# Second cross attention of a two-layer decoder: Wq Wk' multiplied once ahead of the batches, passes skewed over three batches with four slots, one power for the norm scales

### What does this kernel compute?

```python
def _L1_xattn_ref(query, key, value, Wq, bq, Wk, bk, Wv, bv):
    q = jnp.einsum('bld,de->ble', query, Wq) + bq
    k = jnp.einsum('bld,de->ble', key, Wk) + bk
    v = jnp.einsum('bld,de->ble', value, Wv) + bv
    scores = jnp.einsum('bqe,bke->bqk', q, k)
    attn = jax.nn.softmax(scores, axis=-1)
    return jnp.einsum('bqk,bke->bqe', attn, v)
...
x = _layernorm(x + _L1_attn_ref(x, ...), axis=-1)
x = _layernorm(x + _L1_xattn_ref(x, ctx_512, ctx_512, ...), axis=-1)
x = _layernorm(x + _L1_ffn_ref(x, ...), axis=-1)
```

### What was edited?

The product of Wq and Wk' (with the parts that come from the two biases) is made once, ahead of the passes; the keys, their copy and their buffers go, and a batch's context is multiplied by the product directly. The passes are skewed: in pass b the engines work on the values of batch b, the scores of b+1, the transposes of b+2, the input norm of b+3, the statistics behind of b-1, the offsets of b-2 and the outputs of b-3. Tiles that live across passes have four slots, and the loop body holds four passes. The normed tokens `xn` are kept in their slot and added as the residual, and are no longer copied to `res`. The three scales of the output norm are written as powers of three linear functions of one variance, and are made by three small operations and one power.

Core of the diff (removed lines stand in the listing above):

```diff
...
+    shapes = {"bq": [P, KD], "bk": [P, KD], "bvc": [P, KD], "wqT": [P, KD, D], "wkT": [P, KD, P], "wv": [P, D + EXPERTS],
...
+    GROUP, SLOTS = 4, 4
...
-        def steps(engine, body):
...
+        FIRST, STEADY, LAST = -3, 3, B + 3
+        PASSES = (B - 3 - STEADY) // SLOTS
+
+        def steps(engine, body, first):
+            def there(b):
+                return lambda n: 0 <= b + n < B
+            for b in range(first, STEADY):
+                body(b, b % SLOTS, there(b))
+            with engine.Fori(0, PASSES) as i:
+                for n in range(SLOTS):
+                    body(i * SLOTS + (STEADY + n), (STEADY + n) % SLOTS, lambda n: True)
+            for b in range(STEADY + PASSES * SLOTS, LAST):
+                body(b, b % SLOTS, there(b))
...
         def _(pool):
...
+            def norm_in(b, s):
+                pool.wait_ge(aggr_in, b + 1)
+                pool.sem_inc(seen)
+                nc.gpsimd.tensor_scalar(var_in[:], mv_in[:, s, :, 1], 1.0, EPS, ALU.mult, ALU.add).then_inc(var_ready, 1)
+                pool.wait_ge(var_ready, b + 1)
+                nc.gpsimd.tensor_tensor(rstd_in[:, s], var_in[:], half[:, 0], ALU.pow).then_inc(rstd_ready, 1)
+
+            def scales_x5(b, s):
+                pool.wait_ge(aggr_x5, b + 1)
+                pool.sem_inc(seen)
+                for r, (scale, add) in enumerate(((1 + EPS, EPS * EPS), (1 + EPS / 4, EPS * EPS / 4), (1.0, EPS))):
+                    last = nc.gpsimd.tensor_scalar(var_x5[:, r], mv_x5[:, s, :, 1], scale, add, ALU.mult, ALU.add)
+                last.then_inc(varx_ready, 1)
+                pool.wait_ge(varx_ready, b + 1)
+                nc.gpsimd.tensor_tensor(scale_n[:, s], var_x5[:], half[:], ALU.pow).then_inc(scale_ready, 1)
+                pool.wait_ge(scale_ready, b + 1)
+                nc.gpsimd.tensor_copy(tok_scale[:, bass.ds(b * NT, NT)], scale_n[:, s, 0])
+
+            def body(b, s, there):
+                if there(3):
+                    stage_context(b + 3, (s + 3) % SLOTS, there(0) and not (isinstance(b, int) and b == 0))
+                    norm_in(b + 3, (s + 3) % SLOTS)
+                if there(-1):
+                    scales_x5(b - 1, (s - 1) % SLOTS)
...
         def _(pe):
...
-            def project_k(b):
...
+            def fold_q(b, s):
                 pe.wait_ge(ctx_ready, b + 1)
                 for m in range(KD):
+                    last = nc.tensor.matmul(kq_out[:, m], fold[:, m * P:(m + 1) * P], ctx_cur[:, s], start=True, stop=True)
                 last.then_inc(kq_done, 1)
...
+            def scores(b, s):
...
+                nc.tensor.matmul(s_out[:, :, 0:S], fold_bq_rows[:], ctx_cur[:, s].unsqueeze(1).to_broadcast([P, NT, S]),
+                                 start=False, stop=True, skip_group_check=True).then_inc(s_done, 1)
...
+            def fold_parts():
+                for k in range(KD):
+                    nc.tensor.matmul(m_out, wkT[:, k], wqT[:, k], start=k == 0, stop=k == KD - 1)
...
+            def body(b, s, there):
+                if there(0):
                     transpose_probs(b)
+                if there(1):
+                    scores(b + 1, (s + 1) % SLOTS)
+                if there(2):
+                    transpose_x(b + 2, (s + 2) % SLOTS)
+                    fold_q(b + 2, (s + 2) % SLOTS)
+                if there(0):
                     values(b)
+                if there(1):
+                    project_v(b + 1, (s + 1) % SLOTS)
...
         def _(act):
...
-            def copy_k(b):
...
             def copy_kq(b):
                 act.wait_ge(kq_done, b + 1)
+                for m in range(KD):
+                    last = nc.scalar.activation(kq[:, m, 0:S], kq_out[:, m], ACT.Identity, bias=fold_bk[:, m:m + 1])
+                last.then_inc(kq_ready, 1)
...
+            def body(b, s, there):
+                if there(0):
                     copy_pT(b)
+                if there(-3):
+                    final_apply(b - 3, (s - 3) % SLOTS)
+                if there(1):
+                    exponential(b + 1)
+                if there(2):
+                    copy_x(b + 2)
+                    copy_kq(b + 2)
+                if there(-3):
+                    x5_apply(b - 3, (s - 3) % SLOTS)
...
         def _(dve):
+            def stats_of_in(b, s):
+                for t in range(NT):
+                    last = nc.vector.bn_stats(st_in[:, t], res[:, b, t])
+                last.then_inc(stats_in, 1)
+                dve.wait_ge(stats_in, b + 1)
                 dve.sem_inc(seen)
+                for t in range(NT):
+                    last = nc.vector.bn_aggr(mv_in[:, s, t], st_in[:, t])
+                last.then_inc(aggr_in, 1)
...
             def invert_sums(b):
                 dve.wait_ge(exp_ready, b * NT + NT)
+                dve.wait_ge(res_ready, b * NT)
                 nc.vector.reciprocal(rinv[:], rsum[:]).then_inc(inv_ready, 1)
...
+            def body(b, s, there):
+                if there(0):
                     invert_sums(b)
+                    copy_v(b)
+                if there(3):
+                    stats_of_in(b + 3, (s + 3) % SLOTS)
+                if there(1):
+                    maxima(b + 1)
+                if there(-1):
+                    stats_of_x5(b - 1, (s - 1) % SLOTS)
+                if there(-2):
+                    x5_offsets(b - 2, (s - 2) % SLOTS)
+                if there(-1):
+                    aggregate_x5(b - 1, (s - 1) % SLOTS)
+                if there(3):
+                    norm_apply(b + 3, (s + 3) % SLOTS)
+                if there(0):
+                    add_out(b, s)
...
```

More of the change, by code:

```diff
@@ L1648, in load_single_attention_weights @@
     sp.dma_start(w["wqT"][:], i["L1_xattn_WqT"].rearrange("(k p) n -> p k n", p=P)).then_inc(w_loaded, 16)
-    sp.dma_start(w["wk"][:], i["L1_xattn_Wk"]).then_inc(w_loaded, 16)
+    sp.dma_start(w["wkT"][:], i["L1_xattn_WkT"].rearrange("(k p) n -> p k n", p=P)).then_inc(w_loaded, 16)
     sp.dma_start(w["wv"][:, 0:D], i["L1_xattn_Wv"]).then_inc(w_loaded, 16)
@@ L1661, in cross_attention_and_tokens @@
     EPS = 1e-5
-    GROUP = 4
+    GROUP, SLOTS = 4, 4
     with ExitStack() as ctx:
@@ L1671, in sem @@
             return ctx.enter_context(nc.semaphore("E_" + name))
-        wqT, wk, wv, wvT, bq, bk, bvc, bv = (w[k] for k in ("wqT", "wk", "wv", "wvT", "bq", "bk", "bvc", "bv"))
-        bq_rows = sb("bq_rows", [P, KD, P])
+        wqT, wkT, wv, wvT, bq, bk, bvc, bv = (w[k] for k in ("wqT", "wkT", "wv", "wvT", "bq", "bk", "bvc", "bv"))
+        fold = sb("fold", [P, D])
+        fold_bk = sb("fold_bk", [P, KD])
+        fold_bq_rows = sb("fold_bq_rows", [P, P])
         bv_rows = sb("bv_rows", [P, KD, S])
@@ L1678, in cross_attention_and_tokens @@
         gate = sb("gate", [P, KD, E])
[L1679 to L1692, removed]
+        half = sb("half", [P, 3, NT])
+        st_in = sb("st_in", [P, NT, 6])
+        st_x5 = sb("st_x5", [P, NT, 6])
+        mv_in = sb("mv_in", [P, SLOTS, NT, 2])
+        mv_x5 = sb("mv_x5", [P, SLOTS, NT, 2])
+        var_in = sb("var_in", [P, NT])
+        rstd_in = sb("rstd_in", [P, SLOTS, NT])
+        var_x5 = sb("var_x5", [P, 3, NT])
+        scale_n = sb("scale_n", [P, SLOTS, 3, NT])
+        minus = sb("minus", [P, SLOTS, 3, NT])
+        xn = sb("xn", [P, SLOTS, NT, D])
         xT = sb("xT", [P, KD, T])
-        ctx_cur = sb("ctx_cur", [P, S])
-        kT = sb("kT", [P, KD, S])
+        ctx_cur = sb("ctx_cur", [P, SLOTS, S])
         kq = sb("kq", [P, KD, S + E])
@@ L1709, in cross_attention_and_tokens @@
         ps_p = psum("ps_p", [P, 512])
+        ps_m = psum("ps_m", [P, 512])
         ps_o = psum("ps_o", [P, NT, 512])
-        k_out, kq_out = (x[:, 0:2 * S].rearrange("p (k s) -> p k s", k=2) for x in (ps_k, ps_kq))
+        kq_out = ps_kq[:, 0:2 * S].rearrange("p (k s) -> p k s", k=2)
         s_out = ps_s[:, 0:NT * (S + E)].rearrange("p (t s) -> p t s", t=NT)
         g_sum, g_v, g_bias, g_bv = (ps_o[:, 1, 64 * n:64 * n + E] for n in range(4))
-        set_ready, bias_ready, stats, seen, aggr, var_eps, rstd_ready, xn_ready, resid_ready, ctx_ready = map(
-            sem, "set_ready bias_ready stats seen aggr var_eps rstd_ready xn_ready resid_ready ctx_ready".split())
@@ L1717, in cross_attention_and_tokens @@
[L1717 to L1722, removed]
@@ L1723, in cross_attention_and_tokens @@
-        scale_step, scale_ready, minus_ready, x5_ready, x5_out, fin_out = map(
-            sem, "scale_step scale_ready minus_ready x5_ready x5_out fin_out".split())
-        block = ctx.enter_context(nc.Block())
-        def steps(engine, body):
[L1729 to L1736, removed]
+        m_out, mbk_out, mbq_out = ps_m[:, 0:D], ps_m[:, D:D + KD], ps_m[:, D + KD:D + KD + 1]
@@ new lines, in cross_attention_and_tokens @@
+        set_ready, stats_in, stats_x5, seen, aggr_in, aggr_x5, var_ready, rstd_ready, xn_ready, ctx_ready = map(
```

(178 more changed lines are left out.)

25 lines of the change are left out of this document (1 added, 24 removed).

### Where does the old version spend its time?

How to read it: one execution, slowest core, us unless ns; L and a number is a source line. 1 busy time by engine, 2 the same in 40 slices (tenths; PEclk the granted TensorE clock), 3 DMA queues, 4 the chain that set the end, 5 groups by cost and what they waited for, 6 DMA issues and landing times. The chain is left out here.

```text
span 2282.2 us, 60364 instructions
## 1 busy us (share of the span) xinstructions
PE 2105.3 (92%) x23208; PEld 1528.8 (67%) x23208; DVE 1408.7 (62%) x3173; ACT 1111.9 (49%) x2413; POOL 905.6 (40%) x1345
## 2 busy tenths in 40 slices
PE   8999999999999988889999999999997899569996
PEld 6678888888888865556666666666664777446664
DVE  3388888888888875635556555565554588732221
ACT  2333434343433332157777777777774477412221
POOL 2211111111111100026666676666764477524442
PEclk9999999999999998979999999999998899779998
DMA  7400000000000002300000000000000023403330
GB/s 245 137 3 0 0 0 0 0 0 0 0 0 0 1 1 74 97 2 1 1 1 1 1 1 1 1 1 1 1 1 2 25 86 109 148 16 108 111 111 19
DMA packets 50941, 74.56 MB, mean 33 GB/s; under 512 B 7233, under 2 KB 39574, under 8 KB 50760
## 3 DMA queue, kind: packets, MB, share of 16 engines
q1 hardware_dynamic: 47816, 65.79, 8.8%
q0 software_dynamic: 3072, 8.07, 1.1%
HBM read 52.40 MB, written 20.97 MB: 32 GB/s over the span
## 5 line engine op out<-in xcount | busy, mean ns | idle before, releaser
L425 PE MATMUL B_ps_m<-B_wo,B_oT 128*128 128x256 f32 x1024 | 234.5, 382 | 1.2 <-ACT B_oT L543 1.2
L383 PE MATMUL B_ps_m<-B_xT,B_wq 128*128 128x256 f32 x1024 | 229.2, 382 | 0.8 <-ACT B_xT L530 0.8
L1109 POOL TENSOR_SCALAR_AFFINE_SELECT D_att<-D_att 128x1024 f32<-128x1024 f32 x128 | 140.0, 1093 | 202.7 <-DVE D_att L1549 202.7
L383 PEld LDWEIGHTS B_ps_m<-B_xT,B_wq 128*128 128x128 f32 x1024 | 192.2, 190 | 39.5 <-ACT B_kT_group L519 13.1
L1549 DVE TENSOR_TENSOR D_att<-D_ps_s,D_dexp 128x1024 f32<-128x1024 f32 x128 | 156.8, 1225 | 100.0 <-ACT D_dexp L1363 83.4
L425 PEld LDWEIGHTS B_ps_m<-B_wo,B_oT 128*128 128x128 f32 x1024 | 189.6, 190 | 28.4 <-ACT B_oT L543 1.6
L1115 POOL TENSOR_TENSOR D_orms<-D_oms,D_half 128x32 f32<-128x32 f32 x32 | 173.7, 5429 | 14.0 <-DVE D_oms L1562 14.0
L600 DVE TENSOR_REDUCE B_mx<-B_ps_s 128x8 f32<-128x616 f32 x128 | 101.7, 794 | 104.7 <-PE B_ps_s L403 104.6
L525 ACT ACTIVATE B_qT<-B_ps_m 128x512 f32<-128x512 f32 x128 | 76.4, 597 | 166.2 <-PE B_ps_m L383 166.2
L1211 PE MATMUL D_ps_s<-D_q2T,D_kT 32*128 32x256 f32 x1024 | 148.6, 406 | 0.7 <-DVE D_att L1549 0.7
L1211 PEld LDWEIGHTS D_ps_s<-D_q2T,D_kT 32*128 32x128 f32 x1024 | 91.4, 187 | 69.1 <-issue 61.4
(11 more groups left out here) (320 smaller groups left out, 4599.8 us busy)
## 6 DMA issues: line engine op xcount, KB each, us to landing
A_xT<-in_xT SPq DMA_DIRECT2D x16, 512.0 KB, 4.8
res<-in_x SPq DMA_DIRECT2D x16, 512.0 KB, 4.2
x_d<-res SPq DMA_DIRECT2D x8, 1024.0 KB, 4.6
wi<-in_L_ffn_wi SPq DMA_DIRECT2D x8, 1024.0 KB, 5.0
wo<-in_L_ffn_wo SPq DMA_DIRECT2D x8, 1024.0 KB, 7.4
out<-E_fin SPq DMA_DIRECT2D x7, 1024.0 KB, 7.1
C_wgu<-in_L_ffn_gate_up SPq DMA_DIRECT2D x8, 512.0 KB, 3.6
C_wdn<-in_L_ffn_down_proj SPq DMA_DIRECT2D x8, 256.0 KB, 2.8
```

The lines of the kernel that those rows point to most:

```text
L383: last = nc.tensor.matmul(ps_m[:, bank, i * T:(i + 1) * T], wq[:, k, m * P:(m + 1) * P], xT[:, k], start=k == 0, stop=k == KD - 1)
L425: last = nc.tensor.matmul(ps_m[:, bank, 0:D], oT[:, q, r, t * P:(t + 1) * P], wo[:, r * Q + q], start=q + r == 0, stop=q + r == Q)
L1109: nc.gpsimd.affine_select(out=att[:, n % 2], in_=att[:, n % 2], compare_op=ALU.is_ge, fill=0.0, base=0, pattern=[[0, HT], [1, P]], channel ...
```

### How fast was the old version?

| | |
|---|---|
| time, median of 3 (lowest to highest) | 2276.54 us (2275.01 to 2281.23) |
| profiled execution: its time, its span | 2283.97 us, 2282.2 us |
| PE, PEld busy share of the span | 92%, 67% |
| DVE, ACT, POOL busy share | 62%, 49%, 40% |
| mean granted TensorE clock | 0.962 |
| scores of the changed stage, first to last start | 1783.9 to 1960.7 us |

### Did it help?

Run time went down by 1.2%.

The kernel after took 2251.6 us in the median of six runs (2245.76 to 2256.92), beside 2277.76 us for the kernel before on the same chip. The ratio is 0.9877, with a 95% interval of 0.9854 to 0.9900: 1.2% faster. In the profiled executions the span went from 2282.2 to 2249.9 us, and the changed stage, from its first DVE instruction to that of the routing behind it, from 201.7 us (1773.41 to 1975.11) to 171.45 (1772.28 to 1943.73).

A forecast was written before the change was run, and what follows sets the result against it. It took a POOL-DVE loop to bound the pass before (5.60 us) and DVE after (4.85 us): 0.75 us x 31 passes = 23 us, less about 3 for fill and drain, 20 off 2276.5, so 2256 us, range 2242 to 2269.

The forecast's parts named there:

- a sum of 20 us: Whole kernel: 0.75 us x 31 passes = 23 us saved, less about 3 us for fill and drain, off 2276.5 us.
- What bounds it is a loop between POOL and DVE.: Second cross attention, kernel before: DVE and POOL wait on each other for scales and aggregates, setting the 5.60 us pass.
- The change opens that loop.: Second cross attention: input norm no longer waits for output norm; four slots let each run a pass or more ahead.
- PE's saving, 1.1 us a pass, is off the path.: PE: dropping keys and half the key-query product saves about 1.1 us a pass, leaving some 4.0; PE not the bound.
- DVE bounds afterwards, 4.85 us, as 4.17 of work and up to 0.72 of waits on its own results.: Pass after: DVE work 4.17 us plus three waits up to 0.24 each; at most 4.9 us, likeliest 4.85.
- Fill and drain cost 3 us more.: Start and end of the stage: one more pass, partly given back by the shorter norm chain; about 3 us.
- The slower rival, a falling clock: PE, less loaded, drops to clock 0.68, its 4.0 us becoming 5.9 a pass; about 2288 us; slower given 0.07.

### Why the forecast time was right, and the bound it named wrong

The main cause of the gain is the skew with its slots: DVE takes the maxima of the next batch ahead of the sums of the present one, so one batch's chain of dependent steps no longer has to end within one pass. In the loop the pass fell from 5.61 to 4.80 us, 31 x 0.81 = 25 us, and the beginning and end of the stage took 5 us less: 30 us of the stage in the profiled executions, beside 26 us between the medians of the whole kernel. With the product made once and the one power both in, but without the skew, the mean pass was 5.43 us and the time 0.2% below before; with the skew and the one power, but the keys back in every batch, it was 4.76 us (4.68 in the kernel after) and the time 1.0% below; with the skew and the product made once, but POOL's older chain of two powers, 4.98 us and 0.85% below. Four slots and skew were taken together; the skew without either other part was not run.

The prediction was 2256 us, by a sum of 20 us, and 2251.6 was measured, 26 us less than before. That it came so near with the wrong bound is in part luck: the change opened both loops, and the sum took the pass before from the trace and the pass after from DVE's work, so the loop that it named enters no term. Step by step:

- *"What bounds it is a loop between POOL and DVE."* This step failed. Shortening that loop alone, by one power in place of POOL's chain of small steps, took away DVE's wait of 0.58 us on POOL and changed the time by a factor of 1.0002 (0.9987 to 1.0017): DVE waited 0.98 us for the batch's values instead of 0.22. What held the pass was a batch's own chain: maxima, exponential, transposes, values, sums, next maxima, 5.61 us from one maxima to the next in the trace before. The prediction never followed it round. It read the loop from one late pass; in four earlier passes of the same trace (1799 to 1822 us) DVE waits for the values 1.06 to 1.13 us and for POOL not at all, and the pass is 5.61 us there too.
- *"The change opens that loop."* It did, but the time came from opening the other. Moving only the maxima behind the sums again, in the kernel after, gave 2384.34 us beside 2279.95 for the kernel before, and DVE waited 3.69 us for the values in a pass of 9.40; a part of that, by an estimate from the same PE steps 2.85 us of the pass, is PE's clock, which fell to 0.54 to 0.59.
- *PE's saving, 1.1 us a pass, is off the path.* Right for the kernel after: with the keys back the loop's pass is 4.77 us against 4.80, DVE waits for no other engine, and what PE does more is hidden, though it is busy for all 40 of 40 us. Without the skew it is not all off the path: the product made once alone is worth 0.35% (0.9965, 0.9950 to 0.9979), because half of the key-query product stood in the chain between the transposed probabilities and the values.
- *DVE bounds afterwards, 4.85 us, as 4.17 of work and up to 0.72 of waits on its own results.* The bound and the sum are right: three passes of four take 4.72 us and the fourth, where the loop turns back, 5.03 (reciprocals at 1840.41, 1845.44, 1850.16, 1854.88, 1859.60), in the mean 4.80, and of DVE's waits in 1800 to 1920 us none is for another engine. The two terms are off and cancel, which is luck too: DVE is busy 36.97 of 40 us, or 4.44 us a pass, for two aggregates of 0.25 us take the place of one of 0.38 and two statistics of 0.74 that of one of 1.39; the waits on its own results that the profile lists are ten in 25 passes, of 0.15 us.
- *Fill and drain cost 3 us more.* The wrong sign. Beside 31 passes of the loop's length the stage had 27.7 us before (201.7 less 174.0) and 22.65 after (171.45 less 148.8), 5 us less. The last passes leave out the work of batches that don't exist (the last two maxima lie 3.71 us apart, 1927.01 to 1930.72), and a shorter scale chain closes the stage.
- *The slower rival, a falling clock:* it did not come about; the granted clock is 1.00 in the loop. It did come where the maxima were moved back (0.54 to 0.59), so it was a fair rival.

One page bears on how the bound was read. The Trainium skill, "Perfetto Trace Analysis", section "Identifying the Most-Contended Engine", says that matmul busy time is not a good measure of how close PE is to its limit, and that the share of its peak arithmetic and the weight loads' busy share are. For the weight loads the runs agree: PE's 36.56 of 40 us before looked near full, its weight loads were 31.68, and the same matmuls with the skew and the keys in every batch fit into a pass 15% shorter, with the weight loads at 37.37 of 40.

### What carries over to other kernels?

When no engine is full and every pass shows a wait, follow each closed loop through the engines' orders once round and compare their lengths with the pass; a wait that disappears without effect was in the shadow of another. Read early passes as well as a late one: a wait that is not there yet while the pass has its full length does not set it. In a pipeline of batches, an engine that does the first step of the next batch behind the last step of this one makes the batch's whole latency the pass: put the next batch's first step ahead, with a slot to hold it. Only after that do savings of work count, and only on the engine that then bounds or on one that it waits for: here those on POOL (0.30 us a pass by the two traces), while those on PE gave nothing in the loop.

### What did the runs show of the hardware?

PE's clock depended on the order of another engine. In the kernel after, PE was busy 34.11 of 40 us and the granted clock was 1.00, the level of 2.4 GHz. With the maxima behind the sums, in passes of 8.98 us in the mean, PE stood idle for 1.66 us a pass ahead of the transposed probabilities (48.2 us in 29 passes), and the granted clock was 0.54 to 0.59 in every window from 1800 to 2080 us, most of the time the level of 1.2 GHz; it had been 0.63 in the stretch before the stage in the kernel after, with PE busy 22.04 of 40 us. Busy time alone did not tell it, since at the low clock PE was busy 32.30 of 40 us. The Trainium skill, "TensorE: Matmul & The Clock Gate", Part 1, says that a monitor of how busy PE has lately been passes half or all of the clock pulses; the trace agrees as far as the two levels and the idle stretches go.

A POOL power went by its elements: 0.695 us for two in a partition and 1.32 for six in the kernel after, 1.01 for four in the kernel before. Three scales by one power of six (2.05 us with its three small operations) cost less than by two powers in a chain with six small steps (2.9 us without the gaps).

POOL's steps could take longer beside DVE's input norm. The kernel before's E_v took 0.20 us in its first six passes and 0.71 to 0.99 in 22 of the next 23, where it ran beside E_xn; the power of six took 1.89 us beside E_xn in the kernel before with one power, against 1.32 in the kernel after, where it does not run beside it. Not every such step was longer, and why these were is not shown here. By 0.5 us a pass it made POOL's loop before look longer than its own steps are.
